# Attention of a two-image transformer tower: 512-query blocks in hardware loops become unrolled 256-query blocks with values 25 units behind scores

**Trace summary.** The page is one execution under the profiler, slowest core; times in us unless marked ns, Lnnn a source line. Parts: engine busy times, 40 slices in busy tenths (PEclk is TensorE's granted clock), DMA queues, the critical chain, the costliest instruction groups (busy, mean ns, idle before and its releaser), DMA issues. The chain is left out here.

```text
span 2833.1 us, 52941 instructions
## 1 busy us (share of the span) xinstructions
PE 2348.1 (83%) x15478; PEld 1515.8 (54%) x15478; DVE 2002.5 (71%) x3197; ACT 1471.9 (52%) x2410; POOL 1337.8 (47%) x994
## 2 busy tenths in 40 slices
PE   4889889889889874788998898899886388988886
PEld 2445556556556553444555565565555255555554
DVE  4873876876876863794578768777776377777776
ACT  3454555555656552355455565565554255555553
POOL 0341744744754663143347546546646244444442
PEclk9999999999999996998999999999998699999998
DMA  3000000000010013200000100100102423232320
GB/s 87 23 30 1 8 16 16 15 30 15 15 30 15 15 31 83 67 23 16 8 1 16 30 15 15 30 15 15 30 22 56 109 83 85 80 87 70 82 79 19
DMA packets 89508, 104.76 MB, mean 37 GB/s; under 512 B 30797, under 2 KB 66902, under 8 KB 89388
## 3 DMA queue, kind: packets, MB, share of 16 engines
q1 hardware_dynamic: 73836, 72.81, 9.1%
q0 software_dynamic: 13376, 30.34, 3.9%
q10 hardware_dynamic: 2176, 0.01, 0.0%
HBM read 62.28 MB, written 45.21 MB: 38 GB/s over the span
## 5 line engine op out<-in xcount | busy, mean ns | idle before, releaser
L929 POOL TENSOR_TENSOR arena<-arena 128x512 f32 (+1 forms) x512 | 798.5, 1595 | 172.4 <-ACT arena L1001 162.1
L667 PE MATMUL ps<-arena 128*128 (+5 forms) x2112 | 730.8, 346 | 68.4 <-DVE arena L1526 40.3
L668 PE MATMUL ps<-arena 128*128 (+5 forms) x2112 | 728.5, 345 | 0.0
L669 PE MATMUL ps<-arena 128*128 (+5 forms) x2112 | 726.9, 344 | 0.0
L1108 PE MATMUL ps<-arena 128*128 (+1 forms) x2048 | 576.7, 282 | 178.5 <-DVE arena L1012 177.0
L1012 DVE SCALAR_TENSOR_TENSOR arena<-arena 128x512 f16<-128x512 f16 (+1 forms) x512 | 477.1, 934 | 319.7 <-ACT arena L968 220.5
L1017 DVE TENSOR_TENSOR arena<-arena 128x512 f32<-128x512 f32 x512 | 535.0, 1045 | 62.3 <-ACT arena L976 53.1
L1109 PE MATMUL ps<-arena 128*128 (+1 forms) x2048 | 576.6, 282 | 0.0
L1110 PE MATMUL ps<-arena 128*128 (+1 forms) x2048 | 575.9, 281 | 0.0
L976 ACT ACTIVATE arena<-ps 128x512 f32 (+1 forms) x512 | 302.8, 591 | 404.4 <-DVE arena L1012 303.9
L968 ACT ACTIVATE arena<-arena 128x512 f16 (+1 forms) x512 | 322.6, 630 | 193.1 <-PE ps L1110 106.1
(11 more groups left out here) (231 smaller groups left out, 2523.5 us busy)
## 6 DMA issues: line engine op xcount, KB each, us to landing
arena<-in_L_ffn_w SPq DMA_DIRECT2D x18, 1024.0 KB, 11.4
token_rows<-arena SPq DMA_DIRECT2D x16, 1026.0 KB
arena<-in_xT SPq DMA_DIRECT2D x18, 512.0 KB, 4.6
residual_rows<-arena SPq DMA_DIRECT2D x16, 512.0 KB, 2.9
arena<-residual_rows SPq DMA_DIRECT2D x16, 512.0 KB, 4.4
out_tokens<-arena SPq DMA_DIRECT2D x16, 512.0 KB
arena<-token_rows,arena POOLq DMA_INDIRECT x88, 4.0
out_tokens<-arena POOLq DMA_INDIRECT x88, 2.6
```

The costliest lines, as they stand in the source:

```text
L667: nc.tensor.matmul(out, x_hi, y_hi, start=start and i == 0, stop=False)
L668: nc.tensor.matmul(out, x_hi, y_lo, start=False, stop=False)
L669: last = nc.tensor.matmul(out, x_lo, y_hi, start=False, stop=stop and i == len(parts) - 1)
L929: pool.tensor_tensor(x, x, g.m[:], ALU.subtract).then_inc(s.sub, 1)
```

**Starting point.**

| | before |
|---|---|
| time, median of 3 | 2835.26 us |
| profiled execution, span | 2833.1 us |
| TensorE (PE) busy | 2348.1 us, 83% |
| VectorE (DVE) busy | 2002.5 us, 71% |
| ScalarE (ACT) busy | 1471.9 us, 52% |
| GpSimd (POOL) busy | 1337.8 us, 47% |
| instructions | 52941 |

**Computes.**

```python
h = tokenizer(x)                                   # (2, 4096, 256)
h = concatenate([class_row, h], axis=1)            # (2, 4097, 256)
z = layernorm(h)
Q, K, V = z @ Wq + bq, z @ Wk + bk, z @ Wv + bv
scores = einsum('bqd,bkd->bqk', Q, K) / sqrt(256)  # (2, 4097, 4097)
weights = softmax(scores, axis=-1)
h = h + einsum('bqk,bkd->bqd', weights, V)
h = h + experts(layernorm(h))                      # top-1 routing, capacity
```

**Patch.** The unit keeps its size (512 columns), but holds two key tiles for 256 queries. There are 16 blocks of 16 units for each image, and one unrolled sequence of steps on every engine in place of the loops. Scores of unit t run beside values of unit t - 25, across block borders; the panel becomes a ring of 27 units. VectorE takes the largest straight from PSUM and subtracts it with its PSUM copy as an operand; the power-of-two scale of the weights moves into the exponent (`lift`), so GpSimd makes the low part with a plain subtraction. The loop over the two images is unrolled too, and the experts' first weights are loaded after the second image only.

```diff
+QA = 256
+NB = NP // QA
+UNITS = NP // (2 * P)
+TOTAL = NB * UNITS
+LEAD = 25
+SLOTS = LEAD + 2
+RING = 4
+CLS_STEP = 13
+STEPS = TOTAL + LEAD + 14
+SCORE, SHIFT, MISC = 2, 5, 7
...
+            nc.vector.reciprocal(g.lift[:], g.score[:])
+            dve.drain()
+            nc.vector.tensor_tensor(g.lift[:], g.lift[:], g.lift_c[:], ALU.mult)
...
+def ep_evacuate(nc, g, s, dve, j):
+    n, half = j // 2 + 1, slice(j % 2 * 2, j % 2 * 2 + 2)
+    w, rs, cc = g.ck_w[:, j % 2], g.rs[:, half], g.ck_c[:, half]
+    dve.wait_ge(s.pv, (j + 1) * UNITS)
+    if j % 2 == 0:
+        dve.wait_ge(s.o_out, n * 16)
+        dve.wait_ge(s.r_out, n * 16)
+        dve.wait_ge(s.hb, n)
+    dve.wait_ge(s.ck_exp, j + 1)
+    nc.vector.tensor_tensor(rs, g.ps[:, 0:2, D], w, ALU.add)
+    dve.drain()
+    nc.vector.reciprocal(rs, rs)
+    dve.drain()
+    nc.vector.tensor_tensor(cc, rs, w, ALU.mult)
+    nc.vector.tensor_scalar(rs, rs, g.isc[:, 5:6], None, ALU.mult)
+    dve.drain()
+    for u in range(2):
+        t = j % 2 * 2 + u
+        nc.vector.scalar_tensor_tensor(out=g.row[:, t, D:2 * D], in0=g.ps[:, u, 0:D], scalar=g.rs[:, t:t + 1],
+                                       in1=g.hb[:, t], op0=ALU.mult, op1=ALU.add)
...
+def scored(t, after):
+    j, rest = divmod(t - after - (UNITS - 1), UNITS)
+    return j if rest == 0 and 0 <= j < NB else None
+def valued(t, after):
+    return scored(t, after + LEAD)
+def closed(t, after):
+    if t - after == CLS_STEP:
+        return 0
+    j = valued(t, after)
...
+    def kept(v):
+        return g.panel[:, v % SLOTS]
...
+            if b + 1 < B:
+                for k in range(2):
+                    load_strip(g, a, sp, b + 1, k, k, s.early)
+            sp.wait_ge(s.o, 1)
...
+            if b + 1 == B:
+                sp.wait_ge(s.qk, TOTAL)
+                expert_weights(nc, g, a, sp, 0, s.early)
             store(NQB)
-            sp.wait_ge(s.early, 64)
+            sp.wait_ge(s.early, 32)
...
-            def subtract(j, t):
-                x = g.panel[:, t]
-                pool.tensor_tensor(x, x, g.m[:], ALU.subtract).then_inc(s.sub, 1)
...
+            def low(v):
+                pool.wait_ge(s.p_hi2, v + 1)
+                pool.tensor_tensor(g.pl[:, v % RING], kept(v), g.ph[:, v % RING], ALU.subtract).then_inc(s.p_lo2, 1)
+            def bias(n):
+                pool.wait_ge(s.h_in, n * 16)
+                for t in range(SUB):
+                    pool.tensor_tensor(g.hb[:, t], g.hb[:, t], g.bv[:], ALU.add)
+                pool.drain().then_inc(s.hb, 1)
+            for t in range(STEPS):
+                if closed(t, 2) is not None:
+                    ep_pool_root(nc, g, s, pool, closed(t, 2), *size(closed(t, 2)))
+                if 0 <= t - LEAD + 1 < TOTAL:
+                    low(t - LEAD + 1)
+                n = closed(t, 6)
+                if n is not None and n < NQB:
+                    bias(n + 1)
+                n = closed(t, 13)
+                if n is not None:
+                    ep_pool_table(nc, g, s, pool, n, size(n)[1])
...
+            def keep(v):
+                act.wait_ge(s.qk, v + 1)
+                wait(act, s.p_lo2, v - SLOTS + 1)
+                nc.scalar.activation(kept(v), ps[:, SCORE + v % 3], ACT.Copy).then_inc(s.kept, 1)
+            def weights(v):
+                act.wait_ge(s.sub, v + 1)
+                nc.scalar.activation(kept(v), kept(v), ACT.Exp, scale=g.score[:]).then_inc(s.raised, 1)
+            def high(v):
+                act.wait_ge(s.raised, v + 1)
+                wait(act, s.pv, v - RING + 1)
+                nc.scalar.activation(g.ph[:, v % RING], kept(v), ACT.Copy).then_inc(s.p_hi2, 1)
+            for t in range(STEPS):
+                if 0 <= t - 1 < TOTAL:
+                    keep(t - 1)
+                if 0 <= t - LEAD + 3 < TOTAL:
+                    weights(t - LEAD + 3)
+                if 0 <= t - LEAD + 2 < TOTAL:
+                    high(t - LEAD + 2)
...
-            def low(j, t, k):
-                dve.wait_ge(s.p_hi2, (j - 1) * NT + t + 1)
-                nc.vector.scalar_tensor_tensor(out=g.pl[:, k], in0=g.panel[:, t], scalar=P_SCALE, in1=g.ph[:, k],
-                                               op0=ALU.mult, op1=ALU.subtract).then_inc(s.p_lo2, 1)
-            def largest(j, t):
-                dve.wait_ge(s.kept, j * NT + t + 1)
-                nc.vector.tensor_tensor(g.r[:], g.r[:], g.panel[:, t], ALU.max)
-                dve.drain().then_inc(s.maxed, 1)
...
+            def subtract(v):
+                j = v // UNITS
+                if v % UNITS == 0:
+                    dve.wait_ge(s.m_ps, j + 1)
+                x = kept(v).rearrange("p (h q) -> p h q", q=QA)
+                m = ps[:, SHIFT + j % 2, 0:QA].unsqueeze(1).to_broadcast((P, 2, QA))
+                nc.vector.tensor_tensor(x, x, m, ALU.subtract).then_inc(s.sub, 1)
+            def largest(v):
+                j = v // UNITS
+                dve.wait_ge(s.kept, v + 1)
+                r, x = g.r[:, j % 2], ps[:, SCORE + v % 3]
+                if v % UNITS == 0:
+                    wait(dve, s.r_t, j - 1)
+                    nc.vector.tensor_copy(r, x).then_inc(s.maxed, 1)
+                else:
+                    dve.wait_ge(s.maxed, v)
+                    nc.vector.tensor_tensor(r, x, r, ALU.max).then_inc(s.maxed, 1)
+            def key(j):
+                dve.wait_ge(s.ck_made, j + 1)
+                wait(dve, s.ck_exp, j)
+                nc.vector.reduce_sum(g.ck_s[:], ps[:, SHIFT + j % 2, QA:QA + 4].rearrange("p (u h) -> p u h", h=2),
+                                     axis=AX.X)
+                dve.drain().then_inc(s.ck_read, 1)
+            def shift(j):
+                dve.wait_ge(s.r_t, j + 1)
+                wait(dve, s.m_ps, j)
+                nc.vector.reduce_max(g.mq[:], ps[:, MISC].rearrange("p (u k) -> p u k", k=QA), axis=AX.X)
+                dve.drain()
+                nc.vector.tensor_tensor(g.mq[:], g.mq[:], g.ck_s[:], ALU.max)
+                dve.drain()
+                nc.vector.tensor_scalar(g.mq[:], g.mq[:], g.lift[:], None, ALU.subtract)
+                dve.drain()
+                for u in range(2):
+                    nc.vector.tensor_scalar(g.diag[:, u * P:(u + 1) * P], g.ident[:], g.mq[:, u:u + 1], None, ALU.mult)
+                dve.drain().then_inc(s.diag, 1)
+                nc.vector.tensor_tensor(g.ck_d[:], g.ck_s[:], g.mq[:], ALU.subtract).then_inc(s.ck_sub, 1)
+            for t in range(STEPS):
+                j = valued(t, 1)
+                if j is not None:
+                    ep_evacuate(nc, g, s, dve, j)
+                if t == CLS_STEP + 1:
+                    ep_class_row(nc, g, s, dve)
+                if 0 <= t - LEAD + 4 < TOTAL:
+                    subtract(t - LEAD + 4)
+                if 0 <= t - 1 < TOTAL:
+                    largest(t - 1)
...
+            def score(v):
+                j, u = divmod(v, UNITS)
+                wait(pe, s.maxed, v - 2)
+                queries = slice(j * QA, (j + 1) * QA)
+                for h in range(2):
+                    keys = slice((2 * u + h) * P, (2 * u + h + 1) * P)
+                    mm = products(nc, ps[:, SCORE + v % 3, h * QA:(h + 1) * QA],
+                                  [(g.k_hi[:, c, keys], g.k_lo[:, c, keys], g.q_hi[:, c, queries],
+                                    g.q_lo[:, c, queries]) for c in range(DC)])
+                mm.then_inc(s.qk, 1)
+            def value(v):
+                j, u = divmod(v, UNITS)
+                pe.wait_ge(s.p_lo2, v + 1)
+                if u == 0:
+                    pe.wait_ge(s.freed, j + 1)
+                for q in range(2):
+                    for h in range(2):
+                        first, stop = u == 0 and h == 0, u == UNITS - 1 and h == 1
+                        at = slice(h * QA + q * P, h * QA + (q + 1) * P)
+                        hi, lo = g.ph[:, v % RING, at], g.pl[:, v % RING, at]
+                        x, xl = g.v_hi[:, 2 * u + h], g.v_lo[:, 2 * u + h]
+                        nc.tensor.matmul(ps[:, q, 0:VW], hi, x, start=first, stop=False)
+                        nc.tensor.matmul(ps[:, q, 0:D], hi, xl, start=False, stop=False)
+                        mm = nc.tensor.matmul(ps[:, q, 0:VW], lo, x, start=False, stop=stop)
+                mm.then_inc(s.pv, 1)
...
+            def turn_largest(j):
+                pe.wait_ge(s.maxed, (j + 1) * UNITS)
+                for u in range(2):
+                    for h in range(2):
+                        mm = nc.tensor.transpose(ps[:, MISC, (2 * u + h) * P:(2 * u + h + 1) * P],
+                                                 g.r[:, j % 2, h * QA + u * P:h * QA + (u + 1) * P], g.ident[:])
+                mm.then_inc(s.r_t, 1)
+            def spread(j):
+                pe.wait_ge(s.diag, j + 1)
+                pe.wait_ge(s.ck_read, j + 1)
+                nc.tensor.matmul(ps[:, SHIFT + j % 2, 0:QA], g.ones[:], g.diag[:], start=True, stop=True)\
```

(107 more changed lines are left out.)

315 lines of the change are left out of this document (111 added, 204 removed).

**After the run.** The kernel now needs 3.7% less time.

The changed kernel takes 2731.52 us (median of 4 runs, 2726.93 to 2735.38) against 2836.82 us before: a ratio of 0.9633, 95% interval 0.9615 to 0.9651, 105 us less. The profiled execution spans 2733.7 us (2833.1 before).

The account below looks back on a forecast made before the run. TensorE was taken to bound the steady attention; 70 us from borders, 11 (partly given back) from the values-only end and perhaps 5 from closing made about 80 us an image, 160 in all: 2675 us, 8 times in 10 between 2615 and 2750.

Parts of the forecast that it names:

- The step that failed: Borders between 512-query blocks in attention: values 25 units behind scores take them off TensorE's path, 7 borders, 70 us an image.
- TensorE's 12 idle us in a block of 512 queries: Steady attention: of 106 us a block TensorE is busy 94; the 12 idle were put to the block's border.
- two us left of a border's twelve: Block border: of 12 idle us perhaps 2 us remain, for two evacuations of PSUM.
- The passes of VectorE: Attention: two passes of at most 1.08 us a unit, 85 us with closing work, below TensorE's 92; VectorE not the limit.
- The rival: GpSimd's f16 pass takes twice 1.64 us, 3.3 us a unit, and paces all units: 2870 us; chance of slower 0.06.
- The tail: Values-only end after the last scores: 32 units become 25, GpSimd-paced at 1.64 us, 41 us, 11 less, partly given back.
- The closing work: Work after the last values, 40 us: saves perhaps 5 us by expert weights no longer loaded twice.

Follow-up runs that it names:

- run 25: Not a follow-up run: part of "values run 25 units behind the scores", the changed kernel's schedule; that kernel took 2731.52 us.

**Why the prediction came true, and which step of it failed.**

The forecast was 2675 us (2615 to 2750), faster; measured 2731.52. The range and the direction held; the reason given for the gain did not. That the time fell into the range is in part luck: the step that was to give most of the gain was counted some three times too large, and gains that the forecast did not count made up for it.

**Main cause.** The kernel is faster because its passes are divided anew between VectorE and GpSimd, and not, on balance, because the values run 25 units behind the scores. With the new division alone (the largest from PSUM, subtraction on VectorE, low part on GpSimd), in the old loops and the old order, the kernel took 2704.19 us, 135 us less than before; the whole change gained 105. With the new schedule and the old division it took 3032.70 us, 7% slower than before. In that run GpSimd did up to 15 subtractions without a gap, and a VectorE pass was held up to 16.37 us meanwhile; a form with them spaced was not run, so this time holds for the schedule with such bursts only.

Of the 135 us, the largest from PSUM by itself gave 51, and there the cause is shown: that pass fell from 1079 to 681 ns, with nothing else moved between engines. The other 84 us came when subtraction and low part changed engines. Two things changed with that: VectorE's passes met GpSimd's less often (GpSimd was busy for 346 of 794 us in image 1's attention instead of 468 of 860), and the low part no longer stood behind VectorE's closing work. The runs do not divide these two.

**The step that failed: "it takes the border off the path, since values run 25 units behind", 70 us an image.** TensorE's 12 idle us in a block of 512 queries were put down wholly to the border between blocks. In the block from 599 to 705 us the border has 3.6 of them: 1.0 us in front of the turn of the largest and 2.56 in front of the first values. The largest wait, 5.63 us, stands 27 us behind the border, where VectorE normalizes the finished rows for 4.97 us before it makes the next low part; three more of 0.2 to 1.7 us make up most of the rest. The changed kernel did take the border off: no such wait is left there. But it waits for the low part again, 3.2 us at the row variances and 3.0 at the indirect stores, in each block.

**Where the new schedule wins and loses.** Beside the kernel with the new division alone, the changed kernel starts the values of image 1 12.0 us earlier, and its end with values only is 26.1 us shorter (50.4 instead of 76.5). Between the first values and the last scores it takes 53.4 us more (702.2 instead of 648.8). Some 18 us of these are no loss: seven more units do scores and values together there, 7 x 2.62 us as an estimate from the kernel before. Of the other 35 us, 17 are idle time of TensorE and 18 busy time. Over both images the stretch with value matmuls is 56 us longer than with the new division alone, and the way to it 27 us shorter.

**The term that was mis-sized: two us left of a border's twelve.** An image of the changed kernel waits 46.2 us in 14 waits of up to 4.8 us behind GpSimd, some 5.8 us for each block of 512 queries. GpSimd's pass used to be the subtraction, which could run as many tiles ahead as had their largest; the low part that it has now stands one unit, 2.6 us, ahead of its use. Work that GpSimd does in between in program order, a wait of 6.3 us for the row variances and about 5 us of indirect stores, is no longer covered. With the four stores put one into each of four steps the kernel took 2692.56 us. With the closing steps moved one step later as well it took 2679.29 us, next to the forecast 2675. One unit more slack for GpSimd alone gave 2725.53 us, no clear gain: the 38 us that vanished from one wait came back as 29 us more at the turn of the normalized rows, which waits for VectorE. Whether that last wait can be removed was not tried.

**The clock.** After the 3.0 us stall at the stores TensorE ran at a granted clock of 0.50, its 1.2 GHz level, for 3.2 us, which costs some 1.6 us more. The prediction had no term for this. Taking that stall away did not give the 1.6 us back: with the stores spread, the clock fell behind the stall at the variances instead (0.50 to 0.67 over 3.2 us, where it had been 1.00). The kernel before had such stretches as well, 0.50 for 3.2 us behind the 5.63 us wait.

**The passes of VectorE.** The forecast took at most 1.08 us for each and found that VectorE does not limit. It doesn't, but the bound hid the gain: they take 680 and 689 ns and do not vary, and VectorE's busy time in image 1's attention fell from 627.8 to 479.3 us. The Trainium skill's page "SBUF — State Buffer", section "Who interferes with whom", says that a VectorE instruction with two SBUF inputs contends with a GpSimd instruction that reads SBUF, and that one with at most one SBUF input, outside the 2-port performance modes, does not. This case's traces agree: 689 ns with one operand in PSUM against 1079 ns with two in SBUF, GpSimd busy beside both.

**The rival.** The way to a slower kernel, GpSimd's f16 pass at twice the time of the f32 one, did not come: the pass takes 1094 ns against 1637. The shortest pass fell too, from 1257 to 1077 ns, so part of it lies in the form of the pass; how much of the rest comes from VectorE no longer reading beside it, the runs do not divide.

**The tail.** The values-only end was forecast to shrink by 11 us an image, from 52 to 41, with GpSimd pacing it at 1.64 us a unit. The 52 us were misread: in the kernel before, the last score matmul started at 1009.1 us and the last value matmul at 1088.8, 79.7 us with the last border in it. Now they start at 989.0 and 1039.4, 50.4 us. So the end gave 29.3 us an image instead of 11, and GpSimd's pass, 1.09 us, does not pace it. This made up for much of what the borders did not give.

**The closing work.** It was to save 5 us an image. From the last values of image 1 to the first of image 2 the kernel takes 15.4 us less, 5.7 more than the values of image 1 start earlier; behind the last values of image 2 it takes 4.5 us more. What the weights loaded once less have in this was not tried.

**What to carry to other kernels.**

When VectorE and GpSimd both stream SBUF, read the spread of a pass (shortest, median, longest), not its mean: here passes whose longest was two and a half times their shortest were being held, and one operand taken from PSUM and the work moved between the engines were worth more than a deeper pipeline. Before a deep schedule is credited with a gain, run it with the old work and run the new work in the old order; here they lay at 3033 and 2704 us. Count idle time by where it stands: of 12 idle us a block, only 3.6 stood at the border that was blamed for them. And a pass that moves to an in-order engine inherits that engine's other waits: ask how many units of slack it had before and has now.

**What the runs showed that was not expected.**

- A VectorE pass can be held for much longer than one GpSimd instruction. In the new schedule with the old division a 0.69 us pass lasted 16.36 us, until GpSimd had finished 15 subtractions of 1.23 us each that it ran back to back; the longest of all took 16.37 us. The Trainium skill's page "SBUF — State Buffer", section "SBUF: two separate sides", says that the one which starts first gets the port pair for the whole instruction and the other fully blocks; here it blocked for the whole run of instructions. It does not always: in the same kernel, while GpSimd ran six such subtractions in a row from 524.30 us on, a VectorE pass of the same form took 1.76 us. The form of the passes does not make the difference, then; what does stays open.
- Slack moves waits. GpSimd one unit ahead cut its own wait from 46.2 to 8.0 us an image and raised the wait for VectorE's normalization from 3.4 to 32.5.
- A stall of 3.0 us was followed by a stretch at the lower clock level here, 3.2 us at 0.50, while the 3.2 us stall at the variances, in the same profile, was followed by value matmuls 0.33 to 0.34 us apart for each group of three, the pace of the upper level. With the first stall gone, the second was followed by the lower level. So one of two stalls taken away saved its wait, but not the slow stretch.
